# Turning attention probabilities by two transposing DMAs per pair of heads instead of eight TensorE transposes and two ScalarE copies

### What is the reference?

```python
q = rms_norm(x @ q_w + q_b, nq_s).reshape(B, S, H, D)
k_img = rms_norm(img_ctx @ ki_w + ki_b, nki_s).reshape(B, -1, H, D)
v_img = (img_ctx @ vi_w + vi_b).reshape(B, -1, H, D)
scores = jnp.einsum('bshd,blhd->bhsl', q, k) * scale
attn = jax.nn.softmax(scores, axis=-1)
out = jnp.einsum('bhsl,blhd->bshd', attn, v).reshape(B, S, INNER)
return out @ o_w + o_b
```

### Which lines change?

The two parts of the probabilities get buffers of their own, twice as wide: each block of 128 columns (two sequences of 64 keys) becomes four groups of 64 columns, of which the two in the middle are zeroed once. ACT and POOL write the outer two (`by_half`). One transposing DMA of a whole part, 128 partitions by 1024 half-precision elements, then yields `p_T` block-diagonal as before, in another order of its columns. SP issues the DMA for `probs_h` when `probs_hi` has come and that for `probs_l` when `probs_lo` has come; `head_values` waits for both to land. The PE transposes, `bank_t` for them, and ACT's two copies are gone.

To find room in SBUF, `shifted`, the exponentials and the probabilities all lie in `scores`, `h_tmp` lies in `ln_out`, and `res` in `down`; a few waits follow from that.

```diff
-        shifted = sb("shifted", [P, TILE], F32)
-        expd, probs = scores, shifted
+        shifted = expd = probs = scores
-        probs_h, probs_l = scores[:].bitcast(F16)[:, 0:TILE], scores[:].bitcast(F16)[:, TILE:2 * TILE]
+        probs_h, probs_l = sb("probs_h", [P, 2 * TILE], F16), sb("probs_l", [P, 2 * TILE], F16)
-        p_T = sb("p_T", [P, 2, 2, 2, BLOCKS, 2, SEQ], F16)
+        p_T = sb("p_T", [P, 2, 2, BLOCKS, 2, P], F16)
+        def by_half(ap):
+            return ap[:].rearrange("p (b c t) -> p b c t", c=4, t=SEQ)[:, :, 0:4:3, :]
...
 (SP)
+                def turn_probs(pair):
+                    if not pair.exists(n_pairs):
+                        return
+                    need(sp, av_mm, pair + -2, n_pairs, 2)
+                    if pair.first == 0:
+                        sp.wait_ge(zeroed, 7)
+                    for part, (half, ready, done) in enumerate(((probs_h, probs_hi, ph_turned), (probs_l, probs_lo, pl_turned))):
+                        need(sp, ready, pair, n_pairs)
+                        sp.dma_start_transpose(p_T[:, pair.first % 2, part, :, :, :].rearrange("p b i t -> p (b i) t"),
+                                               half[:]).then_inc(done, 16)
                     for u in range(BLOCKS):
+                        turn_probs(at_tile(turn, 8, 2 * u - 1))
...
                         load(*block_of(turn, u, 6))
...
+                        if u > 0 or turn.first > 0:
+                            turn_probs(at_tile(turn, 8, 2 * u))
...
 (PE, head_values)
-                    need(pe, p_out, pair, n_pairs, 2)
+                    need(pe, ph_turned, pair, n_pairs, 16)
+                    need(pe, pl_turned, pair, n_pairs, 16)
-                                           p_T[:, s // 2, p, s % 2, b, :, :], start=i == 0, stop=i == 2)
+                                           p_T[:, s // 2, p, b, :, (s % 2) * SEQ:(s % 2 + 1) * SEQ], start=i == 0, stop=i == 2)
...
-                def turn_probs(pair):
-                    if not pair.exists(n_pairs):
-                        return
-                    need(pe, probs_lo, pair, n_pairs)
-                    need(pe, p_out, pair + -1, n_pairs, 2)
-                    turned = bank_t[:].bitcast(F16).rearrange("p (i h b q) -> p i h b q", i=2, h=2, b=BLOCKS)
-                    for i, part in enumerate((probs_h, probs_l)):
-                        for b in range(BLOCKS):
-                            mm = pe.transpose(turned[:, i, :, b, :], part[:, b * P:(b + 1) * P], ident_h[:])
-                    mm.then_inc(t_mm, 1)
...
 (ACT)
-                        if j % 2 == 0 and pair.exists(n_pairs):
-                            turned_out(j - 1, 1)
...
-                            act.activation(probs_h, probs[:], ACT.Identity).then_inc(probs_hi, 1)
+                            need(act, ph_turned, pair + -1, n_pairs, 16)
+                            act.activation(by_half(probs_h), halves_of(probs), ACT.Identity).then_inc(probs_hi, 1)
...
-                        if j % 2 == 1 and pair.exists(n_pairs):
-                            need(act, t_mm, pair, n_pairs)
-                            if pair.first == 0:
-                                act.wait_ge(zeroed, 7)
-                            turned_out(j, 0)
...
 (POOL)
+                            need(pool, fq_done, b + -1, n_blocks)
...
-                            pool.tensor_tensor(probs_l, probs[:], probs_h, ALU.subtract).then_inc(probs_lo, 1)
+                            need(pool, pl_turned, pair + -1, n_pairs, 16)
+                            pool.tensor_tensor(by_half(probs_l), halves_of(probs), by_half(probs_h), ALU.subtract).then_inc(probs_lo, 1)
...
 (DVE)
-                            need(dve, t_mm, pair + -1, n_pairs)
+                            need(dve, probs_lo, pair + -1, n_pairs)
```

More of the change, by code:

```diff
@@ L622, in main @@
         down = sb("down", [P, DIM], BF16)
-        res = sb("res", [P, DIM], BF16)
+        res = down
         w_scratch = [tuple(t[:, i * 16:(i + 1) * 16] for t in (g_amax, g_expo, g_add, g_top)) for i in range(2)]
         w2_q, w1_q = g_tmp[:].bitcast(BF16), x_ring[:, 3 * RING // 4 * DIM:RING * DIM].bitcast(BF16)
-        first_diag, first_f = (shifted[:, i * 256:(i + 1) * 256].rearrange("p (u t) -> p u t", t=SEQ) for i in range(2))
+        first_diag, first_f = (first_work[:, i * 256:(i + 1) * 256].rearrange("p (u t) -> p u t", t=SEQ) for i in range(2))
         zeroed = sem("zeroed")
@@ L633, in main @@
         stored = [sem(f"stored{u}") for u in range(2)]
-        q_mm, k_mm, v_mm, s_mm, t_mm, av_mm, o_mm = (sem(n) for n in ("q_mm", "k_mm", "v_mm", "s_mm", "t_mm", "av_mm", "o_mm"))
-        q_hi, k_hi, v_hi, av_hi, p_out, exp_done = (sem(n) for n in ("q_hi", "k_hi", "v_hi", "av_hi", "p_out", "exp_done"))
+        q_mm, k_mm, v_mm, s_mm, av_mm, o_mm = (sem(n) for n in ("q_mm", "k_mm", "v_mm", "s_mm", "av_mm", "o_mm"))
+        q_hi, k_hi, v_hi, av_hi, exp_done = (sem(n) for n in ("q_hi", "k_hi", "v_hi", "av_hi", "exp_done"))
+        ph_turned, pl_turned = sem("ph_turned"), sem("pl_turned")
         q_lo, k_lo, v_lo, av_lo, o_added = (sem(n) for n in ("q_lo", "k_lo", "v_lo", "av_lo", "o_added"))
@@ L719, in late_slot, with halves_of @@
             return turn.first * HEADS + j if turn.first < 2 else -1
[L721 to L726, removed]
+        def by_half(ap):
+            return ap[:].rearrange("p (b c t) -> p b c t", c=4, t=SEQ)[:, :, 0:4:3, :]
+        def halves_of(ap):
+            return ap[:].rearrange("p (b i t) -> p b i t", i=2, t=SEQ)
         def value_bias(j):
@@ L863, in _ @@
                 turns(sp, body)
+                turn_probs(last_pair)
                 for b in (late_a, late_b):
@@ L939, in head_values, with values @@
                         return
-                    need(pe, p_out, pair, n_pairs, 2)
+                    need(pe, ph_turned, pair, n_pairs, 16)
+                    need(pe, pl_turned, pair, n_pairs, 16)
                     need(pe, v_lo, quad_end, n_heads)
                     need(pe, o_added, n + -5, n_heads)
+                    values(bank_a, u, s)
+                def values(bank_a, u, s):
                     for b in range(BLOCKS):
@@ L1017, in first_key_factors @@
                     pe.wait_ge(diag_done, 1)
-                    pe.matmul(bank_ff[:, 0:BLOCKS * SEQ], same_batch[:], shifted[:, 0:BLOCKS * SEQ],
+                    pe.matmul(bank_ff[:, 0:BLOCKS * SEQ], same_batch[:], first_work[:, 0:BLOCKS * SEQ],
                               start=True, stop=True).then_inc(fb_mm, 1)
@@ L1025, in first_spread_factors @@
                         mm = pe.matmul(bank_t[:, i * BLOCKS * SEQ:(i + 1) * BLOCKS * SEQ], spread[:, i, :],
-                                       shifted[:, 256:256 + BLOCKS * SEQ], start=True, stop=True)
+                                       first_work[:, 256:256 + BLOCKS * SEQ], start=True, stop=True)
                     mm.then_inc(fs_mm, 1)
@@ L1164, in d_values @@
                         pe.wait_ge(av_lo, n - 1)
[L1165 to L1169, removed]
+                    values(d_value_bank(s), 1, s)
                 def d_out(q, s, heads):
@@ L1390, in last_probs_high @@
                     act.wait_ge(probs_done, n_pairs)
-                    act.activation(probs_h, probs[:], ACT.Identity).then_inc(probs_hi, 1)
+                    act.wait_ge(ph_turned, 16 * (n_pairs - 1))
+                    act.activation(by_half(probs_h), halves_of(probs), ACT.Identity).then_inc(probs_hi, 1)
                 def inputs_high(turn, b, u, bank_p=bank_prep):
@@ L1410, in _ @@
                 ff_gelu(late_b)
-                act.wait_ge(t_mm, n_pairs)
-                for i in range(2):
-                    turned_out(HEADS + 1, i)
                 a_high(2)
@@ L1600, in last_probs_low @@
                     pool.wait_ge(probs_hi, n_pairs)
-                    pool.tensor_tensor(probs_l, probs[:], probs_h, ALU.subtract).then_inc(probs_lo, 1)
+                    pool.wait_ge(pl_turned, 16 * (n_pairs - 1))
+                    pool.tensor_tensor(by_half(probs_l), halves_of(probs), by_half(probs_h), ALU.subtract).then_inc(probs_lo, 1)
                 def weight_rounding(i):
@@ L1620, in _ @@
                 ln_power(Item(BLOCKS))
-                pool.wait_ge(zeroed, 5)
-                for i in range(2):
-                    other = 1 - i
-                    zero(p_T[i * SEQ:(i + 1) * SEQ, :, :, :, :, other, :].rearrange("p a b c d q -> p (a b c d) q"))
-                    pool.wait_ge(zeroed, 6 + i)
+                for t in (probs_h, probs_l):
+                    zero(t[:].rearrange("p (b c t) -> p b c t", c=4, t=SEQ)[:, :, 1:3, :])
                 block_norm(*block_of(start, BLOCKS, 0))
@@ L2042, in last_scores @@
                     dve.wait_ge(s_mm, n_heads)
-                    dve.wait_ge(t_mm, n_pairs - 1)
+                    dve.wait_ge(probs_lo, n_pairs - 1)
                     at = ((n_tiles - 1) % 2) * TILE
```

27 lines of the change are left out of this document (9 added, 18 removed).

### What does the profiler show before the change?

How to read it: one execution, slowest core, us unless ns; L and a number is a source line. 1 busy time by engine, 2 the same in 40 slices (tenths; PEclk the granted TensorE clock), 3 DMA queues, 4 the chain that set the end, 5 groups by cost and what they waited for, 6 DMA issues and landing times.

```text
span 1157.5 us, 26537 instructions
## 1 busy us (share of the span) xinstructions
PE 1071.2 (93%) x10555; PEld 739.1 (64%) x10611; DVE 960.1 (83%) x2137; ACT 722.6 (62%) x1015; POOL 653.7 (56%) x759
## 2 busy tenths in 40 slices
PE   7888999999999999999999999999999999998564
PEld 7655666666666666666666666666666666665433
DVE  6988987878898888888889888888888887787574
ACT  4555566566766676667666667667666666765232
POOL 2335633555666666566566666556666655555455
PEclk9999999999999999999999999999999999999877
DMA  9310000000000000000000000000000000000000
GB/s 359 102 61 28 15 11 10 11 10 6 15 15 15 11 15 15 16 6 15 15 16 15 16 10 15 15 15 6 16 15 6 7 6 6 6 6 6 1 10 23
DMA packets 20955, 27.97 MB, mean 24 GB/s; under 512 B 1936, under 2 KB 17888, under 8 KB 20320
## 3 DMA queue, kind: packets, MB, share of 16 engines
q1 hardware_dynamic: 20672, 26.22, 6.7%
q10 hardware_dynamic: 160, 0.04, 0.0%
HBM read 22.06 MB, written 4.19 MB: 23 GB/s over the span
## 4 chain that ended last, share of the span: by engine, by line
PE 73%; DVE 10%; ACT 5%; issue 4%; POOL 4%; POOLq 0%; DVEq 0%
PE bank L882 24%; PE bank L962 12%; PE bank L931 12%; PE bank L915 6%; PE bank L945 6%; PE bank L1005 2%; PE bank L975 2%; PE bank L1095 2%; PE bank L1076 2%; PE bank L1055 1%; PE bank L1199 1%; PE bank L988 1%; PE bank L1179 1%; DVE a_l L1907 1%; PE bank L1088 1%
## 5 line engine op out<-in xcount | busy, mean ns | idle before, releaser
L1268 ACT ACTIVATE p_T<-bank 64x1024 f16<-64x1024 f16 x128 | 130.2, 1017 | 101.3 <-PE bank L975 99.7
L1907 DVE SCALAR_TENSOR_TENSOR a_l<-bank,vecs,a_h 128x512 f16<-128x512 f32 x124 | 92.6, 747 | 79.1 <-ACT a_h L1314 79.0
L962 PE MATMUL bank<-wo_h,a_h 128*128 128x256 f16 x480 | 130.7, 272 | 13.6 <-issue 13.5
L962 PE MATMUL bank<-wo_h,a_l 128*128 128x256 f16 x480 | 130.8, 273 | 0.0
L962 PE MATMUL bank<-wo_l,a_h 128*128 128x256 f16 x480 | 130.8, 272 | 0.0
L1501 POOL TENSOR_TENSOR shifted<-scores,row_max 128x512 f32<-128x512 f32 x63 | 65.6, 1042 | 101.3 <-DVE row_max L1879 101.3
L1278 ACT ACTIVATE q_h<-bank,vecs 128x512 f16<-128x512 f32 x128 | 87.9, 687 | 45.2 <-PE bank L882 45.0
L1660 DVE TENSOR_TENSOR v_l<-bank,v_h 128x512 f16<-128x512 f32 x128 | 88.0, 688 | 32.5 <-ACT v_h L1296 32.0
L1298 ACT ACTIVATE k_h<-bank,vecs 128x512 f16<-128x512 f32 x128 | 87.4, 683 | 33.3 <-PE bank L882 33.1
L1512 POOL TENSOR_TENSOR shifted<-scores,row_inv 128x512 f32<-128x512 f32 x63 | 65.7, 1043 | 70.6 <-DVE row_inv L1913 70.5
L915 PE MATMUL bank<-k_h,q_h 128*128 128x64 f16 x1024 | 103.0, 193 | 1.1 <-DVE k_l L1885 1.1
(11 more groups left out here) (368 smaller groups left out, 3496.8 us busy)
## 6 DMA issues: line engine op xcount, KB each, us to landing
x_ring<-in_x_dram SPq DMA_DIRECT2D x32, 128.0 KB, 2.1
c_in<-in_ctx_dram SPq DMA_DIRECT2D x30, 128.0 KB, 2.0
out_dram<-y_out SPq DMA_DIRECT2D x27, 128.0 KB, 1.7
raw_k<-in_L_xattn_ki_w_dram SPq DMA_DIRECT2D x4, 512.0 KB, 5.6
raw_q<-in_L_xattn_q_w_dram SPq DMA_DIRECT2D x4, 512.0 KB, 9.9
raw_v<-in_L_xattn_vi_w_dram SPq DMA_DIRECT2D x1, 2048.0 KB, 18.0
x_ring<-in_L_xattn_nq_s_dram SPq DMA_DIRECT2D x1, 1024.0 KB, 9.5
ff_area<-in_L_xattn_nki_s_dram SPq DMA_DIRECT2D x1, 1024.0 KB, 11.3
```

The lines of the kernel that those rows point to most:

```text
L962: mm = pe.matmul(bank_o[:, 0:DIM], a[:, quad % 2, h, s * P:(s + 1) * P], w[:, head * DIM:(head + 1) * DIM], start=h == 0 and i == 0, stop= ...
L1268: act.activation(dst, src, ACT.Identity).then_inc(p_out, 1)
L1907: dve.scalar_tensor_tensor(a_l[:, (u - 1) % 2, s, :], product_bank(j, "a")[:], value_bias(j), a_h[:, (u - 1) % 2, s, :], ALU.add, ALU.subt ...
```

### What were the times without the change?

| | us |
|---|---|
| median of three runs | 1159.17 |
| lowest and highest | 1158.54, 1160.21 |
| the profiled execution, its own time | 1159.25 |
| its span in the profile | 1157.5 |

### What was predicted before the run?

PE and DVE were taken to bound the kernel together, DVE's round deciding after the change. Middle 23.4, last tile 5.3, first 195 us 2.6 and tail 2.6 gave 33.9 us off 1159.25: 1125 us, range 1108 to 1150.

### Faster or slower?

Faster: a run takes 2.6% less time than it did.

The changed kernel takes 1128.93 us, the median of four runs (1127.67 to 1131.77), against 1159.69 us for the kernel before in the same comparison. The ratio is 0.9737, with a 95% interval of 0.9714 to 0.9760: faster by 2.6%. The forecast was 1125 in a range of 1108 to 1150.

A forecast was written before the change was run, and what follows sets the result against it.

The forecast's parts named there:

- The bound: Middle tiles: DVE's round, 31.3 us a quad without the copy, outlasts PE's 30.8; 1.0 us a quad gained, 23.4 in all.
- Transposing DMAs: Two a pair, between the probabilities and `head_values`: each lands in 2.5 us, hidden, the second about four us early.
- the upper bound: For each transposing DMA: 1,024 packets of 256 bytes at 60 ns, taking 3.84 us of all 16 engines.
- the fourth rival: A transposing DMA does its eight blocks in turn, 13.6 us each DMA: about 1845 us; chance 0.05.
- the point from which a transfer decides: Ahead of `head_values`: landings stop being hidden when one transfer takes over 3.1 us of the engines.
- The last tile: From 950 us on, the second copy and the transposes leave the chain: 1.47 us a quad, 5.3 us in all.
- The tail: At the last pair, `d_values(2)` no longer waits for transposes and two copies: 2.6 us gained.
- The first 195 us: While POOL rounds weights and PE often waits: 0.7 us a quad over 3.7 quads, 2.6 us gained.
- PE as the bound: Rival: in the middle PE sets the pace and DVE follows, 1.52 us a quad gained, 1113 us; chance 0.17.
- More meetings of DVE and POOL: Rival: one more slowed DVE instruction of 0.65 us falls into each quad, 1144 us; chance 0.17.
- Late or serial landings: Two rivals: second DMA late by 1.5 us a pair, 1252 us, chance 0.08; blocks in turn, about 1845, chance 0.05.
- No gain: Rival: the gain is eaten whole by the order of SP's queue or by traffic, 1159 us; chance 0.03.

The follow-up runs named there:

- the doubled one: The changed kernel with the low part turned twice, the second DMA issued when the first has landed and values waiting for it: 1150.77 us.
- the control: The changed kernel itself, unaltered, measured again beside the second run with 24 idle PE transposes in two first-tile slots: 1129.11 us.
- the filler: The changed kernel with 24 idle PE transposes ahead of `spread_factors` in slots 8 and 12 of the first tile: 1126.48 us, again 1125.42.

### Why was the prediction right, and where it was not?

**The bound.** Right in the main: PE and DVE were both near it, ACT's second copy in the slot with `s = 2` was a gate, and what follows when it goes is DVE's round. The forecast was 1.0 us a quad and 31.3 for the quad; it was 0.94 and 31.34. `a_l` was to wait "about 1.1 us in both even slots" and waits 1.14. PE was to idle 0.5, before `out_block`, and idles 0.42, half of it there. That DVE's round sets the changed kernel is shown by the chain and by the run with `rk_diag` moved. Not right is how the kernel before was bound: by a round of PE and one of DVE, each 32.28, of which DVE's shrinks by the copy alone. By that, cutting the transposes and keeping the copies would have brought nothing, and it brought 0.69 a quad; the copy stood in a loop that goes through PE as well. DVE's own round, once the copy is gone, is what the prediction said, 31.3, and DVE's waits fell as it read them (`a_l` and `v_l` 10.1 us a tile, after 13.5); but that 32.28 less the copy's 1.02 comes so near to it is in part luck.

**Transposing DMAs.** Right that they are hidden, but for 1.0 us in three pairs; the landing is 3.2 us at the median (3.0 at the least, 5.1 at the most), inside the 2.5 to 3.5 I named, above the 2.5 I took for the sum. Each DMA makes 1,056 packets (135,168 more over 128 DMAs), close to the upper bound's 1,024, but a packet costs 24 ns of one engine (24.9% of 16 x 1129.8 us less 6.7% of 16 x 1157.5, over 135,168) and not 60. So the engines are taken for 1.6 us a DMA and not for 3.84. The Trainium skill, "DMA: Bandwidth & Descriptors", section "Latency and other measured facts", gives 261 GB/s for DMA transposes, measured on one kernel; here the trace shows 262,144 bytes in 1.6 us, 164 GB/s: slower, and still hidden. The Trainium skill, "VectorE: DVE Perf Modes", section "The three transpose paths", gives 1,309 ns for a 128x128 by DMA; here eight of them in one DMA land in 3.2 us and not in 10.5, so the price is not one per block. The advice for TensorE that the fourth rival takes from the same page of the Trainium skill stands in its section "Rules for kernel authors"; here the way by TensorE, with its two copies on ACT, is the slower one.

**The room.** I counted 7 us less 0.5 from `probs_l` to the values, from one pair; in the middle the trace has 6.4 to 7.1 us in every second pair and 5.3 in the others, and 3.9 and 3.4 in the two pairs of the last tile whose values waited. The point from which a transfer decides was right in kind, as the doubled one showed, but it lay nearer than I said.

**The last tile.** Forecast 1.47 us a quad, measured 31.03 - 29.46 = 1.57 by `row_max`, 6.3 us over four quads where I had 5.3.

**The tail.** Forecast 2.6 us. `d_values(2)` now starts right behind `d_out`, as forecast. From the last `row_max` to the end it took 94.7 us before and 92.6 now: 2.1.

**The first 195 us: the step that failed.** "Between 0 and 1.5 a quad for 3.7 quads, I take 0.7, 2.6 us." It brought nothing in the two traces of the changed kernel (1.3 us lost, 0.5 gained); 2.1 us of gain are there when the clock is kept. The term lacked a cost: where PE is not the bound, a wait that is taken away from it came back as a longer one at the next gate, and behind it PE ran at 0.50. In the profiled execution another 2.2 us were lost ahead of the first pair, by chance. The sum was made for a profiled execution, and this one took 1131.77, 6.4 above it. Up to the eleventh `row_max` 3.5 us were lost where the sum had 3.3 to gain (2.6, and 0.7 of the middle's); from there to the last one 29.0 were gained (845.9 us became 816.9) where it had 28.0; and the tail fell 0.5 short: 6.8 - 1.0 + 0.5 = 6.3. The median lies 2.8 us under this execution, and the control's trace 2.3, in which the first part was shorter.

**Rivals.** PE as the bound: excluded by the run with `rk_diag` moved. More meetings of DVE and POOL: `rk_diag` still takes 0.92 us and `h_expo` 0.86, and DVE's work in a tile fell by 0.3 us, so nothing was added; but the meetings that were there already are part of the bound. Late or serial landings: not here, but for the three pairs above. No gain: no.

### What carries over to other kernels?

Before pricing a removed instruction, list the loops that can set the pace, those that pass through several engines too, each with its length, and take the difference of the longest before and after: here 0.90 us of PE work and 1.02 us of ScalarE work, each worth two thirds of the gain alone, together gave 0.94. A transposing DMA of this size is a fair exchange for PE work where some 5 us lie between the last write and the first read (it landed 3.1 to 4.9 us after the write); measure that room from the write to the read in the trace, for the shortest case too. When the loop that now decides is not PE's, the next step is there: moving one small multiplication, which ran beside a GpSimd instruction, from VectorE to an idle ScalarE, with the filler, brought the kernel to 1116.99 us, 3.7% under before.

### What did the runs show of the hardware?

A transposing DMA holds SP's queue for 1.24 us at the median, against 0.33 to 0.53 for a plain one of the middle, so that two in a row stand at least 1.28 us apart. Here `probs_l` was written at 508.25, when the first still held the queue (the DMAs on SP from 505 to 516 us):

```profile
507.08 1.24 SPq L851 DMA_TRANSPOSE p_T<-probs_h  x1
508.36 1.34 SPq L851 DMA_TRANSPOSE p_T<-probs_l  x1
514.17 0.35 SPq L875 DMA_DIRECT2D out_dram<-y_out  x1
```

Two small VectorE instructions on SBUF that start while GpSimd runs one end with it. In the changed kernel's trace `rk_diag` takes 0.92 us in the 26 cases in which a GpSimd instruction was running at its start, and ends 0.05 us after that one each time; in the two without it takes 0.20. `h_expo` takes 0.62 us or more beside GpSimd (25 cases) and 0.17 alone (2). `f_block`, which reads PSUM, takes 0.28 us either way. One of each (timelines of POOL and DVE):

```profile
505.30 1.04 POOL L1497 TENSOR_TENSOR scores<-scores,row_inv 128x512 f32<-128x512 f32 x1
505.47 0.92 DVE L1688 TENSOR_SCALAR rk_diag<-diag_of,rms 128x64 f32<-128x64 f32 x1
507.09 1.16 POOL L1512 TENSOR_TENSOR probs_l<-scores,probs_h 128x512 f16<-128x512 f32 x1 [0.74 <-ACT probs_h L1287]
507.41 0.86 DVE L160 TENSOR_SCALAR h_expo<-h_amax 128x8 int32<-128x8 int32 x1
```

And 24 useless transposes, about 1.4 us of PE, in two places made the kernel 2.5 to 3.7 us faster; PE's granted clock then stayed at 1.00 over the stop that had ended in 0.50.
